# Three further chunks of single rows per four groups (40 by SyncE, 184 by ScalarE per group in all), and the ratings' one-hot on VectorE

**Profile.** How to read it: one execution, slowest core, us unless ns; L and a number is a source line. 1 busy time by engine, 2 the same in 40 slices (tenths; PEclk the granted TensorE clock), 3 DMA queues, 4 the chain that set the end, 5 groups by cost and what they waited for, 6 DMA issues and landing times.

```text
span 2544.0 us, 54823 instructions
## 1 busy us (share of the span) xinstructions
PE 2413.5 (95%) x9987; PEld 1493.7 (59%) x9987; DVE 2035.4 (80%) x3508; ACT 1580.9 (62%) x2658; POOL 1891.5 (74%) x2006
## 2 busy tenths in 40 slices
PE   4999999999999999999999999999999999999997
PEld 3666566566565665656556565665656556565654
DVE  3788788788787887878788778887888888788887
ACT  2666666666666665666566666666666666666664
POOL 7777777777777777777777777777777777777773
PEclk9999999999999999999999999999999999999999
DMA  4333323222222222222222222222222222222220
GB/s 98 61 63 62 62 58 63 63 62 61 57 62 62 62 62 61 57 62 62 62 61 57 62 62 62 61 61 58 62 62 62 61 57 62 62 62 61 60 58 25
DMA packets 123046, 155.36 MB, mean 61 GB/s; under 512 B 70183, under 2 KB 85486, under 8 KB 122638
## 3 DMA queue, kind: packets, MB, share of 16 engines
q0 software_dynamic: 64064, 131.33, 21.8%
q1 hardware_dynamic: 48718, 18.99, 4.5%
q10 hardware_dynamic: 9984, 2.58, 0.7%
HBM read 150.61 MB, written 2.10 MB: 60 GB/s over the span
## 4 chain that ended last, share of the span: by engine, by line
PE 34%; POOL 29%; issue 15%; ACTq 9%; DVE 7%; DMA 3%; ACT 2%; SPq 0%; POOLq 0%; DVEq 0%
POOL gathered L436 29%; PE ps_l L981 7%; PE ps_a L1013 6%; PE ps_l L900 5%; PE ps_a L900 5%; ACTq L520 4%; ACTq L247 3%; PE ps_t L964 3%; DMA gathered<-in_item_emb,idx 3%; PE ps_a L1015 2%; PE ps_l L983 2%; ACTq L517 2%; PE ps_bc L1031 1%; DVE expo_w L724 1%; DVE e L714 1%
## 5 line engine op out<-in xcount | busy, mean ns | idle before, releaser
L436 POOL DMA_INDIRECT gathered<-in_item_emb,idx x2001 | 1890.3, 945 | 611.5 <-issue 602.2
L730 DVE SCALAR_TENSOR_TENSOR x_lo<-ps_l,x_hi 128x512 fp32r<-128x512 f32 x511 | 350.6, 686 | 380.2 <-ACT x_hi L537 375.9
L537 ACT ACTIVATE x_hi<-ps_l 128x512 fp32r<-128x512 f32 x511 | 300.5, 588 | 494.4 <-issue 345.0
L981 PE MATMUL ps_l<-e,w_f 128*128 128x512 f32 x1022 | 536.7, 607 | 57.2 <-DVE x_lo L730 57.0
L1013 PE MATMUL ps_a<-x,wa_f 128*128 128x512 f32 x1018 | 519.8, 592 | 0.0
L745 DVE SCALAR_TENSOR_TENSOR a_lo<-ps_a,a_hi 128x512 fp32r<-128x512 f32 x509 | 349.2, 686 | 75.8 <-ACT a_hi L549 70.9
L983 PE MATMUL ps_l<-onehot,rating_st 128*128 128x512 f32 x511 | 406.0, 795 | 0.0
L1015 PE MATMUL ps_a<-ind,user_st 128*128 128x512 f32 x509 | 405.0, 796 | 0.0
L543 ACT ACTIVATE x<-ps_l,b_col 128x512 f32<-128x512 f32 x510 | 348.8, 684 | 85.9 <-issue 75.6
L557 ACT ACTIVATE a<-ps_a,ba_col 128x512 f32<-128x512 f32 x508 | 350.2, 689 | 31.1 <-PE ps_a L900 6.0
L714 DVE COPY e<-ps_t 128x512 f32<-128x512 f32 x512 | 349.2, 682 | 12.1 <-PE ps_t L964 8.3
(11 more groups left out here) (107 smaller groups left out, 2747.4 us busy)
## 6 DMA issues: line engine op xcount, KB each, us to landing
user_rows<-in_user_emb SPq DMA_DIRECT2D x3968, 0.5 KB
gathered_x<-in_item_emb ACTq DMA_DIRECT2D x3968, 0.5 KB
gathered<-in_item_emb,idx POOLq DMA_INDIRECT x2001
gathered_pair<-in_item_emb ACTq DMA_DIRECT2D x1024, 0.5 KB
gathered_pair<-in_item_emb SPq DMA_DIRECT2D x1024, 0.5 KB
rate_raw<-in_ratings SPq DMA_DIRECT2D x128, 80.0 KB
idx<-in_edge_idx SPq DMA_DIRECT2D x128, 8.0 KB
x<-in_node_of_edge SPq DMA_DIRECT2D x1, 2048.0 KB, 14.5
```

The costliest lines, as they stand in the source:

```text
L436: return nc.gpsimd.indirect_dma_start(out=dst, out_offset=None, in_=table, in_offset=bass.IndirectOffsetOnAxis(ap=index, axis=0))
L730: nc.vector.scalar_tensor_tensor(x1_lo[:, k, :], ps_l1[:], 0.0, x1_hi[:, k, :], ALU.max, ALU.subtract).then_inc(s_x1_lo, 1)
L981: nc.tensor.matmul(ps_l1[:], w1_f[:, 0, :], e[:, t % 2, :], start=True, stop=False)
```

**Old kernel.**

| what | value |
|---|---|
| time, median of 3 runs | 2546.12 us (2545.47 to 2546.14) |
| profiled execution: time, span | 2545.9 us, 2544.0 us |
| granted TensorE clock | 0.998 |
| TensorE (PE) busy | 2413.5 us, 95% |
| VectorE (DVE) busy | 2035.4 us, 80% |
| ScalarE (ACT) busy | 1580.9 us, 62% |
| GpSimd (POOL) busy | 1891.5 us, 74%, 2006 instructions |
| chain that ended last | PE 34%, POOL 29%, issue 15%, ACTq 9%, DVE 7%, DMA 3% |

**Computes.**

```python
N, DEG, D = (4096, 64, 128)                 # tables: 100000 users, 100000 items, 5 ratings
e = item_emb[uv_adjacency]                  # 262144 rows of 128 floats
r = rating_emb[ratings]
p = user_emb[nodes]
x = relu(concatenate([e, r], axis=-1) @ w1 + b1)
x = relu(x @ w2 + b2)
pb = broadcast_to(p[:, None, :], x.shape)
a = relu(concatenate([x, pb], axis=-1) @ wa1 + ba1)
a = relu(a @ wa2 + ba2)
logits = (a @ wa3 + ba3)[..., 0]
attn = softmax(logits, axis=-1)
out = einsum('nk,nkd->nd', attn, x)
```

**Change tried.** The one chunk of `gathered_pair` in each second group becomes three chunks in each four groups (`gathered_a`, `gathered_b`, `gathered_a` again). Each group of a four loads 96 of these rows, where each group of a pair loaded 64; SyncE loads 40 of the 96 (32 of the 64 before), and ScalarE 56 of them (32 before) beside the 128 of `gathered_x`, so 184 in all (160 before). The loops of all engines go in fours. ScalarE's loads are spread anew over the rounds, and its offsets are read for two rounds exactly (20 and 28 in turn; 20 each time before). The one-hot moves from ScalarE (Abs and Relu) to VectorE, one `is_equal` against a column in PSUM; TensorE gets three waits on it, ahead of its writes to that bank.

```diff
-HALF = P // 2
-X_SP, X_PHASE = 32, 8
-X_LIST = HALF + P
-X_LIGHT, X_HEAVY = (2, 2, 2, 6), (2, 2, 2, 2)
-X_AFTER = [X_LIGHT if r % QT in (0, QT - 1) else X_HEAVY for r in range(GT)]
-X_LOAD = 20
-FIRST, FIRST_PAIR = 3, 4
+FOUR = 4
+EXTRA = 3 * P // FOUR
+X_SP, X_PARTS = 40, (12, 12, 8, 8)
+X_LIST = EXTRA + P
+X_AFTER = [[(3, 2, 3, 4), (2, 2, 2, 2), (3, 3, 3, 5), (3, 3, 3, 5)][r % QT] for r in range(GT)]
+FIRST = 3
...
+        def extra_of(k, place):
+            chunk, row = divmod(EXTRA * k + place, P)
+            return chunk, row
...
+        gathered_extra = (gathered_a, gathered_b, gathered_a)
...
             # SyncE
-            def load_items(part, odd):
-                at = X_PHASE * part
-                offsets = load_offsets(mybir.EngineType.SP, x_off[0:1, at:at + X_PHASE], ITEMS)
-                for k, offset in enumerate(offsets):
-                    row = HALF * odd + at + k
-                    sp.dma_start(gathered_pair[row:row + 1, :].bitcast(U8),
-                                 row_at(item_bytes, offset)).then_inc(s_pair_sp, 16)
+            def load_items(part, k):
+                at = sum(X_PARTS[:part])
+                offsets = load_offsets(mybir.EngineType.SP, x_off[0:1, at:at + X_PARTS[part]], ITEMS)
+                for place, offset in enumerate(offsets, at):
+                    chunk, row = extra_of(k, place)
+                    sp.dma_start(gathered_extra[chunk][row:row + 1, :].bitcast(U8),
+                                 row_at(item_bytes, offset)).then_inc(s_extra[chunk], 16)
...
             # GpSimd
-                        if odd and (r, c) == (PAIR_TILE, PAIR_CHUNK):
+                        if turn and (r, c) == (PAIR_TILE, PAIR_CHUNK):
                             continue
...
             # ScalarE
-            def make_onehot(g, q):
-                act.wait_ge(s_rate, (g + 1) * 16 * QT)
-                nc.scalar.activation(apart[:], rate_raw[:, q, :], ACT.Abs, scale=-1.0,
-                                     bias=cst[:, C_RATING:C_RATING + 1]).then_inc(s_apart, 1)
-                act.wait_ge(s_apart, g * GQ + q + 1)
-                nc.scalar.activation(onehot[:, q % 2, :], apart[:], ACT.Relu, scale=-1.0,
-                                     bias=cst[:, C_ONE:C_ONE + 1]).then_inc(s_onehot, 1)
...
-                size = min(X_LOAD, HALF - X_SP + rows_of(g) - at)
+                size = min(sum(map(sum, X_AFTER[r:r + 2])), EXTRA - X_SP + rows_of(g) - at)
...
             # VectorE
+            step(nc.vector.tensor_copy(ps_rating, cst[:, C_RATING:C_RATING + 1]))
...
+            def make_onehot(g, q):
+                dve.wait_ge(s_rate, (g + 1) * 16 * QT)
+                nc.vector.tensor_tensor(
+                    onehot[:, q % 2, :], rate_raw[:, q, :],
+                    ps_rating.broadcast_to([P, TILE]), ALU.is_equal
+                ).then_inc(s_onehot, 1)
...
                     if r == R_PX and has_next:
                         user_split(g + 1)
+                    if r in R_ONEHOTS:
+                        q = (R_ONEHOTS.index(r) + 1) % GQ
+                        if q and group_live(g, 0):
+                            make_onehot(g, q)
+                        if not q and has_next:
+                            make_onehot(g + 1, q)
...
             # TensorE
-                        if odd and r == PAIR_TILE:
-                            pe.wait_ge(s_pair_sp, g * (16 * X_SP) + 16 * X_SP)
-                            pe.wait_ge(s_pair_act, g * (16 * (HALF - X_SP)) + 16 * (HALF - X_SP))
+                        if turn and r == PAIR_TILE:
+                            pe.wait_ge(s_extra[turn - 1], g * (4 * P) + (16 * P - 4 * P * turn))
...
                     if r == R_OUT and group_live(g, 1):
...
+                            pe.wait_ge(s_onehot, g * GQ + 4)
...
                     if r == R_DEN_T and group_live(g, 1):
                         pe.wait_ge(s_den_w, g)
+                        if group_live(g, 0):
+                            pe.wait_ge(s_onehot, g * GQ + 3)
...
                     if r == R_PT and has_next:
...
+                        pe.wait_ge(s_onehot, g * GQ + 4)
                         transpose_user(g + 1)
```

More of the change, by code:

```diff
@@ L158, in build_program @@
         rate_raw = sb("rate_raw", [P, GQ, TILE], I32)
-        apart = sb("apart", [P, TILE])
         onehot = sb("onehot", [P, 2, TILE], F32R)
@@ L162, in build_program @@
         nidx = sb("nidx", [P, 1], I32)
-        gathered_x, gathered_pair = sb("gathered_x", [P, D]), sb("gathered_pair", [P, D])
+        gathered_x = sb("gathered_x", [P, D])
+        gathered_a, gathered_b = sb("gathered_a", [P, D]), sb("gathered_b", [P, D])
         nidx_row, user_off = sb("nidx_row", [1, P], I32), sb("user_off", [1, P], I32)
@@ L187, in build_program @@
         ps_out = ps_ut = ps_m[:, 0:P]
-        ps_den = ps_m[:, P:P + 1]
+        ps_den, ps_rating = ps_m[:, P:P + 1], ps_m[:, P + 1:P + 2]
         ps_row = ps_m[:, P + 2:P + 2 + QT]
@@ L203, in build_program @@
         s_x_act = sem("s_x_act")
-        s_pair_sp, s_pair_act = sem("s_pair_sp"), sem("s_pair_act")
+        s_extra = [sem(f"s_extra{k + 1}") for k in range(FOUR - 1)]
         s_user = [sem(f"s_user{k + 1}") for k in range(P // USER_ROWS)]
@@ L212, in build_program @@
         s_a1_lo, s_mul, s_sum = sem("s_a1_lo"), sem("s_mul"), sem("s_sum")
-        s_apart, s_onehot = sem("s_apart"), sem("s_onehot")
+        s_onehot = sem("s_onehot")
         s_ut, s_utc, s_uw = sem("s_ut"), sem("s_utc"), sem("s_uw")
@@ L262, in groups, with fours, extra_rows, extra_pieces @@
                 group(GROUPS, last_rounds)
[L264 to L272, removed]
+        def fours(eng, group, last_rounds):
+            for k in range(FOUR):
+                group(k, GT, k)
+            with eng.Fori(1, GROUPS // FOUR - 1) as p:
+                for k in range(FOUR):
+                    group(p * FOUR + k, GT, k)
+            for k in range(FOUR):
+                group(GROUPS - FOUR + k, GT, k)
             if last_rounds:
                 group(GROUPS, last_rounds, 0)
+        def extra_of(k, place):
+            chunk, row = divmod(EXTRA * k + place, P)
+            return chunk, row
+        def extra_rows(k, chunk):
+            return max(0, min(P, EXTRA * (k + 1) - P * chunk))
+        def extra_pieces(k):
+            first, last = extra_of(k, 0)[0], extra_of(k, EXTRA - 1)[0]
+            return [(chunk, P * chunk - EXTRA * k) for chunk in range(first, last + 1)]
+        gathered_extra = (gathered_a, gathered_b, gathered_a)
+        def lists_in(g, k):
+            before = 16 * sum(len(extra_pieces(j)) + 1 for j in range(k + 1)) - 40 * k
+            return 40 * g + before - (16 if isinstance(g, int) and g == GROUPS - 1 else 0)
         END = TILES - GT
@@ L280, in bc_bank @@
             return ps_t if t > HT and t % 2 else ps_bc
-        def lists_in(g):
-            return 32 * g + (16 if isinstance(g, int) and g == GROUPS - 1 else 32)
         @block.sync
@@ L300, in load_nidx, with load_xidx @@
                              ).then_inc(s_nidx_row, 16)
-            def load_xidx(g, odd):
+            def load_xidx(g, k):
                 col = PAIR_TILE % QT * CPT + PAIR_CHUNK
[L304 to L308, removed]
+                for chunk, place in extra_pieces(k):
+                    at, end = max(0, place), min(EXTRA, place + P)
+                    with nc.allow_non_contiguous_dma(reason="row numbers of part of a chunk"):
+                        sp.dma_start(xidx_row[0:1, at:end],
+                                     edge_idx[g - k + chunk + 1, PAIR_TILE // QT, at - place:end - place,
+                                              col:col + 1].rearrange("p a -> a p")
+                                     ).then_inc(s_xidx_row, 16)
                 if group_live(g, -1):
@@ L311, in load_xidx @@
                     with nc.allow_non_contiguous_dma(reason="row numbers of one chunk"):
-                        sp.dma_start(xidx_row[0:1, HALF:X_LIST],
+                        sp.dma_start(xidx_row[0:1, EXTRA:X_LIST],
                                      edge_idx[g + 1, X_TILE // QT, :, col:col + 1]
@@ L361, in _ @@
             halves, listed = sp.alloc_register("halves"), sp.alloc_register("listed")
[L362 to L365, removed]
+            sp.reg_mov(staged, FOUR + 2)
+            sp.reg_mov(encoded, FOUR * GQ + GQ)
+            sp.reg_mov(halves, 2 * (FOUR + 1))
+            sp.reg_mov(listed, FOUR + 1)
             def wait_counted(semaphore, counted, g, value):
@@ L372, in count, with group @@
                     sp.reg_add(register, register, by)
-            def group(g, _, odd):
+            def group(g, _, turn):
                 more = group_live(g, 0) and group_live(g, -1)
@@ L385, in group @@
                     wait_counted(s_x_off, listed, g, lambda g: g + 1)
-                    load_xidx(g + 1, 1 - odd)
+                    load_xidx(g + 1, (turn + 1) % FOUR)
                     count(listed, 1, g)
```

(95 more changed lines are left out.)

**Effect.** Run time went up by 7.3%.

The changed kernel takes 2732.4 us (median of 5 runs, 2729.1 to 2737.4), the kernel before 2545.8 us: 1.0735 times as long (95% interval 1.0721 to 1.0750), 187 us slower, with eight gathers fewer. The profiled execution has a span of 2730.6 us at a mean granted clock of 0.988; the forecast was 2539 us.

A forecast was written before the change was run, and what follows sets the result against it. The prediction took GpSimd's gathers to bound the kernel: 2546.1 us less 10.0 us for eight gathers gives 2536.1 us, plus 3 us for short stalls gives 2539 us, range 2534 to 2566 us.

The forecast's parts named there:

- even in sum: ScalarE's sequencer: 24 more rows a group, +6.2 us, against eight one-hot passes fewer, -5.8 us, would about cancel.
- 8 x 1.25 = 10.0 us off GpSimd: GpSimd: eight gathers fewer at 1.25 us each save 10.0 us, 0.31 us a group, the whole gain if others keep up.
- I allow 3 us in all for short stalls: Whole kernel: 3 us added for short stalls that TensorE's slack doesn't cover, giving 2539 us.
- its slack is about 0.6 us in each of 32 groups: TensorE: only just faster than GpSimd, it waited for gathers 22 times, 19.7 us in all; slack shrinks to about 0.3 us.
- The way to the other side: Later x_hi and x_lo hold TensorE's L981 0.3 us more a quad: 2565 us; slower by over 0.2% had chance 0.29.

**Why the prediction was wrong.**

The cause of the 187 us is ScalarE's instruction stream. Each group gives it 24 more single-row DMAs to issue (184 in place of 160) and more offsets to read, and it had no room for them: with those 24 rows left out and ScalarE's layout as before, all else of the change kept, the kernel took 2559.6 us against 2732.4 us as changed and 2545.8 us before. So 173 us are ScalarE's rows and their layout, and 14 us are all the rest.

**Where it was wrong: "ScalarE's sequencer issues 24 more rows a group at 0.26 us, +6.2 us, and loses eight one-hot passes of 0.72 us, -5.8 us", taken as "even in sum".** The step was off in these sizes.

- A row costs 0.31 us of the stream, not 0.26 us. The 0.26 us was a pair's length, 0.52 us, halved; but from the start of one issue to the next it is 0.31 us, as a run of five rows in 1.43 us shows. 24 rows are 7.4 us.
- The further offsets were in no term of the sum. A read of 28 offsets took 2.00 us where one of 20 took 1.52 us; that is 0.5 us, four times a group, 1.9 us.
- A pass's busy time is not stream time. With the two passes put back on ScalarE in the changed kernel it took 2772.3 us, 40 us more, so taking them away was worth 1.2 us a group (1.9 us in the groups without a return of the loop), net of what the compare costs, and not 5.8 us. The stream issues rows while an activation runs: in the kernel before, no row was issued during the first pass, as the second waits for it, but two were issued beneath the second, which runs from 1224.25 to 1224.97 us. So only a part of the passes' time had held the stream up.

```profile
1223.49 0.72 ACT L490 ACTIVATE apart<-rate_raw,cst 128x512 f32<-128x512 int32 x1
...
1224.41 0.52 ACTq L520 DMA_DIRECT2D gathered_x<-in_item_emb  x2
```

- By these sizes the balance is an estimate of +7 to +8 us a group (7.4 + 1.9, less 1.2 to 1.9), and not +0.4 us. The groups without a return took 76.3 us before, 77.4 us with the 24 rows left out and 82.9 us as changed (means over the loop): of 6.6 us more, 5.5 us are ScalarE's rows and their layout.

**The room of ScalarE was never worked out.** Its busy share of 62% said nothing: in the changed kernel that share fell to 52% while its sequencer's part of the chain rose from 9% to 43%. Counted from the timeline, a quad (four rounds, a quarter of a group) of the changed kernel gives its stream 48 rows, 14.9 us, and two reads of offsets, 3.5 us, together 18.4 us. GpSimd's pace leaves a quad 19.4 us, and all starts of activations and the wait for `shifted`, the exponential's input, are still to come; it takes 20.8 us. The Trainium skill (DMA: Bandwidth & Descriptors, "Latency and other measured facts") gives a floor of about 600 ns for a `tensor_load`. The trace agrees: the reads of 20 and 28 offsets, at 1.52 and 2.00 us, lie above it.

**"8 x 1.25 = 10.0 us off GpSimd": right about GpSimd, worthless here.** The gathers fell to 1993 at the same 944 ns, but GpSimd waited 171 us for slots, as it no longer set the pace. Even with the 24 rows left out it did not: the chain of that run has TensorE (PE) at 52% and no GpSimd (POOL).

**"I allow 3 us in all for short stalls": mis-sized.** With nothing but the one-hot moved to VectorE the kernel before took 2566.2 us, 20 us more, and the chain went from GpSimd to TensorE and VectorE. The prediction counted the compares' busy time, 2.8 us a group, but gave TensorE's new waits on the compare no term: in that run they held one write of TensorE 26 times, for 24.7 us in all. In the changed kernel that wait is 48.1 us, but it is not the cause of the loss, as without it, the passes back on ScalarE, the kernel was 40 us slower. Moving the one-hot costs 20 us where TensorE and VectorE are nearly the bound and gains 40 us where ScalarE is.

**TensorE: "its slack is about 0.6 us in each of 32 groups". A mean that hid two kinds of group.** Before, groups without a return of the loop averaged 76.3 us and groups with one 79.8 us, around GpSimd's 78. With the loop of four alone, TensorE stood still for 2.5 us at a return shown and then ran at half clock, and the time stayed at 2545.4 us, since the other groups had up to 1.9 us each to catch up. The change used that up, so the returns now count: groups with one average 90.0 us and the others 82.9 us, 5 x 7.1 = 36 us of the changed kernel's time. The forecast had no term for returns. They are not a loss by the longer loop, though: with the one-hot on VectorE and the loop of two left, twelve returns cost 3.3 us each, 40 us, and that kernel took 2566.2 us where the one with the fours and the 24 rows left out took 2559.6 us.

**The way to the other side named the wrong wait.** It had TensorE's first-layer matmuls held by VectorE's x_lo, and 19 us lost net. That wait fell, from 57.0 to 32.1 us; the holds came at the logits, which waited for ScalarE's `a` (105.9 us by the weight loads, 0.6 us before), at the broadcast (62.0 us, 8.5 before) and at GpSimd's freed slots (170.6 us, 8.2 before). A late in-order stream holds all that it feeds, and the first consumer looked at is not where it must show.

Two other ways with the same rows were measured. With ScalarE at 160 rows and SyncE at 64 in place of 40, SyncE became the bound (its sequencer had 69% of the chain) at 2785.5 us. With ScalarE's 184 rows spread evenly the time was 2835.2 us, so their layout alone moves it by 103 us. Why by so much stays open, and no run shows whether a layout better than the change's exists. Nor does the run with the rows left out separate the 24 rows from their layout.

**What to carry to other kernels.**

Before giving an engine more DMAs to issue, add up its instruction stream in one period of the steady part: issues from start to start, register moves and reads of offsets with them, and the in-order waits behind which nothing can be issued. Compare that with the pace of the bound; busy shares leave all of it out. Work moved off such an engine relieves it by what its stream waited for, not by what the unit was busy. A wait that the move adds on another engine needs a term of its own, and an engine that the bound hides can have its slack spent by loop returns already.

**What the runs showed of the hardware.**

- In loops of four groups TensorE stood for 4.12 us at a return in the changed kernel (3.58 to 4.35 us at the five) and 2.54 us in the kernel before with that loop, both with no wait that the profile shows; in the loop of two its matmuls had no such stop. The Trainium skill (Advanced Engine Details and Errata, "Control Flow Timing") puts a compare-and-branch at about 108 ns. The measured stops are far longer, so such a branch alone does not account for them.
- The profile's instruction queue q8 points to instructions being fetched anew. It moved 21 packets in each run with loops of two and 91 in each with loops of four, of 16 KB each. In the kernel before none moved from 500 to 2340 us, which is within the loop; in the changed kernel it was 65, one of them in each of the five stops. With the loop of four alone the one at the return shown moved just ahead of the stop, from 1580 to 1581 us. That q8 serves TensorE, and that the stop is a wait for it, is inferred.

```profile
q8 instruction: 21, 0.34, 0.1%
```

stands on the page of the kernel before, and with the loop of four alone:

```profile
q8 instruction: 91, 1.49, 0.3%
```

- After such a stop the granted clock was 0.50 (1.2 GHz), and the x2 group of L1005 took 1.92 us where it took 1.02 us at full clock. The Trainium skill (TensorE: Matmul & The Clock Gate, "Part 1: The HAM clock gate") says that the gate has only a half rate and the full rate. The trace agrees: 0.50 in the stretch from 1703.90 to 1707.00 us, 1.00 from 1711.00 to 1716.00 us.
- Single-row DMAs of 0.5 KB leave ScalarE's stream at 0.31 us each: five of them span 1.43 us from 1653.91 us, and an activation runs beside the first ones only. On SyncE it is 0.32 us (twelve span 3.80 us).
- One compare of a 128x512 int32 tile in SBUF with a PSUM column took 0.68 us on VectorE (the mean of 16 in the changed kernel was 678 ns), where the two passes of ScalarE took 0.72 us each.
